# Router logits from the turned attention sums, with centred router weights folded into the output weights

### Which function is being tuned?

```
attn   = softmax(causal(clip(Q @ K.T)) / sqrt(24)) @ V         # (B, S, 256)
x      = layernorm(x + attn @ W_O)                             # no scale, no shift
logits = x @ Wg                                                # (B*S, 8)
probs  = softmax(logits);  topk_p, topk_i = top_k(probs, 2)
y      = sum over the two of topk_p * (relu(x @ W1[e] + b1[e]) @ W2[e] + b2[e])
x      = layernorm(x + y)
```

### Which lines change?

With A the attention output, r = x + A W_O and Wc = Wg with each column's mean over the 256 rows taken off, the logits are rstd * (r Wc) = rstd * (x Wc + A (W_O Wc)). So:

- `gm`, the first job of the prologue: ones times `wgate` gives the column sums; VectorE centres `wgate` and copies it into eight free columns of `wkr`. The `kr` job, which runs over the tokens anyway, then yields x Wc in rows of `kr_part` (now two buffers). `wgate` is loaded ahead of `wkr` on the same queue.
- `wt` and `wg`, in the body of batch 0 at units 10 and 14: W_O is turned, and W_O Wc goes to `wgo`.
- `lg` reads the turned attention output (`attn_t`) as it stands for `wo`, with `wgo` in place of `wgate`, and adds x Wc by two more matmuls. The `x1t` jobs, four a batch with their ScalarE copies, are gone. rstd comes in by one more multiplication ahead of the router's exponential.
- The plan: the late jobs stand in another order, rstd and norm 8 units later, route to positions 6 units sooner; the tail has its steps on tiles 0 to 8 and not 0 to 11, and one `lg` stands in the last body.

```diff
-PLAN = [dict(at=[0, 2, 10, 12], wo=[4, 8, 14, 16], ot=[6, 18]),
-        dict(x1t=[0, 2, 10, 12], lg=[4, 8, 16, 18], ot=[6, 14], x_t=[20, 22]),
-        dict(rk=[0], x_t=[2, 4], c_t=[8, 10], kr=[12, 16, 18], ot=[6, 14]),
+PLAN = [dict(at=[0, 2, 12, 14], wo=[8, 10, 22], lg=[4, 16, 20], ot=[6, 18]),
+        dict(wo=[0], lg=[2], ot=[6, 14], rk=[18], x_t=[20, 22]),
+        dict(x_t=[2, 4], c_t=[8, 10], kr=[12, 16, 18], ot=[6, 14]),
-RSTD_AT, NORM_AT, ROUTE_AT, EXP_AT, GATES_AT, POS_AT = 20, 22, 44, 46, 47, 50
+RSTD_AT, NORM_AT, ROUTE_AT, EXP_AT, GATES_AT, POS_AT = 28, 30, 38, 40, 41, 44
+WG_JOBS = {10: ("wt", 0), 14: ("wg", 0)}
-LAST_JOBS = {3 * PER_G + 16: ("at", 0), 3 * PER_G + 18: ("at", 1)}
+LAST_JOBS = {3 * PER_G + 16: ("at", 0), 3 * PER_G + 18: ("at", 1), 3 * PER_G + 20: ("lg", 0)}
-PROLOGUE = [("x_t", 0), ("x_t", 1), ("x_t", 2), ("x_t", 3), ("c_t", 0), ("kr", 0), ("c_t", 1), ("kr", 1),
+PROLOGUE = [("gm", 0), ("x_t", 0), ("x_t", 1), ("x_t", 2), ("x_t", 3), ("c_t", 0), ("kr", 0), ("c_t", 1), ("kr", 1),
-        ("tile", 0), ("ot", 7), ("norm", 0),
-        ("tile", 1), ("at", 2), ("at", 3),
-        ("tile", 2), ("wo", 2), ("wo", 3),
-        ("tile", 3), ("x1t", 0), ("x1t", 1), ("norm", 1),
-        ("tile", 4), ("lg", 0),
-        ("tile", 5), ("lg", 1), ("x1t", 2), ("x1t", 3),
-        ("tile", 6), ("route", 0), ("lg", 2),
-        ("tile", 7), ("rk", 0), ("gates", 0), ("lg", 3),
-        ("tile", 8), ("place", 0), ("route", 1),
-        ("tile", 9), ("rk", 1), ("gates", 1), ("send", 0),
-        ("tile", 10), ("place", 1),
-        ("tile", 11), ("send", 1)]
+        ("tile", 0), ("lg", 1), ("ot", 7), ("norm", 0),
+        ("tile", 1), ("at", 2), ("at", 3), ("route", 0),
+        ("tile", 2), ("lg", 2), ("rk", 0), ("gates", 0),
+        ("tile", 3), ("wo", 2), ("wo", 3), ("lg", 3),
+        ("tile", 4), ("norm", 1), ("route", 1),
+        ("tile", 5), ("rk", 1), ("gates", 1), ("place", 0),
+        ("tile", 6), ("send", 0),
+        ("tile", 7), ("place", 1),
+        ("tile", 8), ("send", 1)]
-SCATTERS_FROM = 10
+SCATTERS_FROM = 8
...
+                    elif kind == "gm":
+                        pe.wait_ge(s_wkr, 16 * 2)
+                        pe.wait_ge(s_setup, 2)
                         for dt in range(DT):
+                            mm = nc.tensor.matmul(misc[:, 0:QUAD], ones[:], wgate[:, dt, :],
+                                                  start=dt == 0, stop=dt == DT - 1)
...
                     elif kind == "lg" and n % 2 == 0:
-                        pe.wait_ge(taken["x1t"], b * 4 + n + 2)
+                        pe.wait_ge(taken["at"], b * 4 + n + 2)
                         for m in range(2):
                             for dt in range(DT):
                                 to = QUAD * (2 * m + dt)
-                                mm = nc.tensor.matmul(misc[to:to + QUAD, 0:2 * P], wgate[:, dt, :],
-                                                      attn_t[:, m, dt, :], start=True, stop=True)
+                                nc.tensor.matmul(misc[to:to + QUAD, 0:2 * P], wgo[:, dt, :],
+                                                 attn_t[:, m, dt, :], start=True, stop=dt > 0)
+                        for m in range(2):
+                            to, of = QUAD * 2 * m, QUAD * (n + m)
+                            mm = nc.tensor.matmul(misc[to:to + QUAD, 0:2 * P], ident[:, of:of + QUAD],
+                                                  kr_part[:, b % 2], start=False, stop=True)
...
+                act.wait_ge(s_zero, 1)
+                act.dma_start(wgate[:, :, 0:E], wg.rearrange("(t p) n -> p t n", p=P)).then_inc(s_wkr, 16)
                 act.wait_ge(s_zero, 2)
                 act.dma_start(wkr[:, :, DH:DH + DR], w_kr.rearrange("(t p) n -> p t n", p=P)).then_inc(s_wkr, 16)
...
+                    step(nc.vector.tensor_tensor(dlt[:, ts], top[:, ts], top[:, ts, 0:1].to_broadcast(sh), ALU.subtract))
+                    dve.wait_ge(s_rstd, part(b, h))
+                    nc.vector.tensor_tensor(dlt[:, ts], dlt[:, ts], rstd[:, ts].to_broadcast(sh),
+                                            ALU.mult).then_inc(s_dexp, 1)
...
```

More of the change, by code:

```diff
@@ L147 @@
 SCORES_AT, PROJ_RING_AT, HOLDER = score_ring()
-ACT_TAKES = ("x_t", "c_t", "v", "at", "x1t")
-LATE = ("at", "wo", "x1t", "lg", "rk")
+ACT_TAKES = ("x_t", "c_t", "v", "at", "wt")
+LATE = ("at", "wo", "lg", "rk")
 NEXT = ("x_t", "c_t", "kr", "v")
-JOBS = {"proj": 8, "ot": 8, "at": 4, "wo": 4, "x1t": 4, "lg": 4, "rk": 1, "x_t": 4, "c_t": 2,
+JOBS = {"proj": 8, "ot": 8, "at": 4, "wo": 4, "lg": 4, "rk": 1, "gm": 1, "wt": 1, "wg": 1, "x_t": 4, "c_t": 2,
         "kr": 3, "v": 4}
-PROLOGUE = [("x_t", 0), ("x_t", 1), ("x_t", 2), ("x_t", 3), ("c_t", 0), ("kr", 0), ("c_t", 1), ("kr", 1),
+PROLOGUE = [("gm", 0), ("x_t", 0), ("x_t", 1), ("x_t", 2), ("x_t", 3), ("c_t", 0), ("kr", 0), ("c_t", 1), ("kr", 1),
             ("proj", 0), ("kr", 2), ("proj", 1)]
@@ L159 @@
 TAIL = [("pv", 0), ("wo", 0), ("pv", 1), ("wo", 1), ("pv", 2), ("acc", 7),
-        ("tile", 0), ("ot", 7), ("norm", 0),
-        ("tile", 1), ("at", 2), ("at", 3),
-        ("tile", 2), ("wo", 2), ("wo", 3),
-        ("tile", 3), ("x1t", 0), ("x1t", 1), ("norm", 1),
-        ("tile", 4), ("lg", 0),
-        ("tile", 5), ("lg", 1), ("x1t", 2), ("x1t", 3),
-        ("tile", 6), ("route", 0), ("lg", 2),
-        ("tile", 7), ("rk", 0), ("gates", 0), ("lg", 3),
-        ("tile", 8), ("place", 0), ("route", 1),
-        ("tile", 9), ("rk", 1), ("gates", 1), ("send", 0),
-        ("tile", 10), ("place", 1),
-        ("tile", 11), ("send", 1)]
-TAIL += [step for k in range(PLAN_STAGES) for step in (("tile", 12 + k), ("plan", k))]
-TAIL += [("tile", n) for n in range(12 + PLAN_STAGES, LOOP_START)]
-TAIL_ACC = (("at", 2), ("wo", 2), ("x1t", 0), ("lg", 0), ("x1t", 2), ("lg", 2), ("lg", 3))
-SCATTERS_FROM = 10
[4 rows of a table added]
+        ("tile", 4), ("norm", 1), ("route", 1),
[3 more added lines that the diff above has]
+        ("tile", 8), ("send", 1)]
+TAIL += [step for k in range(PLAN_STAGES) for step in (("tile", 9 + k), ("plan", k))]
+TAIL += [("tile", n) for n in range(9 + PLAN_STAGES, LOOP_START)]
+TAIL_ACC = (("ot", 7), ("at", 3), ("rk", 0), ("wo", 3), ("rk", 1))
+SCATTERS_FROM = 8
 def banks_before(sequence):
@@ L347, in layer @@
         latent = sb("latent", [P, S], where=A)
-        kr_part = sb("kr_part", [P, QUARTER], where=A)
+        kr_part = sb("kr_part", [P, 2, QUARTER], where=A)
+        ones = sb("ones", [P, P], where=A)
+        wgo = sb("wgo", [P, DT, QUAD], where=A)
         kr = sb("kr", [P, S], where=A)
@@ L358, in layer @@
         gate_all = sb("gate_all", [P, TOPK, TILES], where=A)
+        wo_t = attn_t[:].rearrange("p i t n -> p (i t n)")[:, 0:DT * D].rearrange("p (t n) -> p t n", t=DT)
         total = p_sb[:].rearrange("p a b (t d) -> p a (b t) d", d=D)
@@ L459, in body @@
                         x_in_load(b + 1, 3)
-                sp.wait_ge(s_zero, 1)
+                sp.wait_ge(s_zero, 3)
                 sp.dma_start(wup[0:LAT, :, :, 0:DH].rearrange("p g j d -> p (g j) d"),
@@ L468, in _ @@
                 sp.dma_start(wo[:], w_o.rearrange("(t p) n -> p t n", p=P)).then_inc(s_later, 16)
-                sp.wait_ge(s_zero, 3)
-                sp.dma_start(wgate[:, :, 0:E], wg.rearrange("(t p) n -> p t n", p=P)).then_inc(s_later, 16)
                 sp.dma_start(tri[:], c_tri.rearrange("a p n -> p a n")).then_inc(s_later, 16)
@@ L621, in job @@
                             mm = nc.tensor.matmul(misc[:, i * QUARTER:(i + 1) * QUARTER],
-                                                  sel[:, 2 * (n - 1) + i, :], kr_part[:], start=True, stop=True)
+                                                  sel[:, 2 * (n - 1) + i, :], kr_part[:, b % 2], start=True, stop=True)
                     elif kind == "v":
@@ L652, in job @@
                                                       start=dt == 0, stop=dt == DT - 1)
-                    elif kind == "x1t":
-                        pe.wait_ge(s_x1, b * 8 + 2 * n + 2)
+                    elif kind == "gm":
+                        pe.wait_ge(s_wkr, 16 * 2)
+                        pe.wait_ge(s_setup, 2)
                         for dt in range(DT):
-                            for t in range(2):
-                                mm = nc.tensor.transpose(misc[:, (dt * 2 + t) * P:(dt * 2 + t + 1) * P],
-                                                         z[:, b % 2, 2 * n + t, dt * P:(dt + 1) * P], ident[:])
+                            mm = nc.tensor.matmul(misc[:, 0:QUAD], ones[:], wgate[:, dt, :],
+                                                  start=dt == 0, stop=dt == DT - 1)
+                    elif kind == "wt":
+                        for nt in range(DT):
+                            for kt in range(DT):
+                                mm = nc.tensor.transpose(misc[:, (nt * DT + kt) * P:(nt * DT + kt + 1) * P],
```

(61 more changed lines are left out.)

### What did one profiled run look like?

The page is one execution under the profiler, slowest core; times in us unless marked ns, Lnnn a source line. Parts: engine busy times, 40 slices in busy tenths (PEclk is TensorE's granted clock), DMA queues, the critical chain, the costliest instruction groups (busy, mean ns, idle before and its releaser), DMA issues.

```text
span 827.4 us, 19775 instructions
## 1 busy us (share of the span) xinstructions
PE 750.9 (91%) x5787; PEld 432.6 (52%) x5788; DVE 477.8 (58%) x1466; ACT 465.5 (56%) x882; POOL 320.5 (39%) x445
## 2 busy tenths in 40 slices
PE   6898999999999999999999789999999999999930
PEld 3322333433333433333433224888999999999920
DVE  2565566687666787665687886356543333332334
ACT  2768667568658558668557674333434343434308
POOL 2132122042546041546141574235655443344435
PEclk9999999999999999999999999999999999999975
DMA  6002800010103010103010115477999888888758
GB/s 164 1 2 73 285 2 1 1 53 26 52 8 122 1 53 27 44 10 103 1 42 12 46 40 181 122 210 179 263 274 259 216 216 206 216 206 214 163 135 300
DMA packets 74253, 93.69 MB, mean 113 GB/s; under 512 B 9696, under 2 KB 53568, under 8 KB 74048
## 3 DMA queue, kind: packets, MB, share of 16 engines
q1 hardware_dynamic: 59488, 73.77, 28.6%
q0 software_dynamic: 13296, 17.83, 11.7%
q10 hardware_dynamic: 1392, 1.12, 0.5%
HBM read 65.30 MB, written 27.41 MB: 112 GB/s over the span
## 4 chain that ended last, share of the span: by engine, by line
PE 74%; DVE 9%; ACT 6%; issue 4%; POOL 3%; DMA 2%; SPq 1%; DVEq 0%; ACTq 0%; POOLq 0%
PE scores L699 16%; PE scores L784 14%; PE scores L795 14%; PE acc L719 11%; ACT p_sb L835 5%; PE misc L650 3%; PE scores L633 3%; DVE p_sb L1127 2%; PE misc L627 2%; PE scores L772 2%; PE misc L638 2%; PE misc L607 1%; DVE fst L1332 1%; POOL expert_in_scratch L1368 1%; PE misc L621 1%
## 5 line engine op out<-in xcount | busy, mean ns | idle before, releaser
L835 ACT ACTIVATE p_sb<-scores 128x1024 f32<-128x1024 f32 (+3 forms) x384 | 295.3, 816 | 143.8 <-PE scores L699 143.7
L1127 DVE TENSOR_SCALAR p_sb<-p_sb 128x1024 f32<-128x1024 f32 (+3 forms) x384 | 227.0, 604 | 109.0 <-ACT p_sb L835 105.6
L1349 POOL TENSOR_SCALAR_AFFINE_SELECT p_sb<-p_sb 128x256 f32<-128x256 f32 x256 | 111.8, 449 | 312.9 <-DVE p_sb L1127 312.9
L699 PE MATMUL scores<-heads 32*128 32x512 f32 (+3 forms) x1536 | 178.1, 532 | 22.3 <-ACT p_sb L835 19.4
L1401 POOL DMA_INDIRECT x_scratch<-x_in,dest x71 | 110.3, 1553 | 149.6 <-DMA x_scratch<-x_in,dest 68.7
L936 ACT ACTIVATE x_t<-scores,b_t 128x128 f32<-128x128 f32 x284 | 81.0, 368 | 147.8 <-PE scores L784 132.2
L719 PE MATMUL acc<-p_sb,v_aug 128*17 128x512 f32 (+3 forms) x1536 | 161.0, 491 | 0.0
L784 PE MATMUL scores<-x_t,w_sb 128*128 128x128 f32 x1136 | 138.6, 275 | 0.4 <-ACT x_t L927 0.4
L795 PE MATMUL scores<-w_sb,x_t 128*128 x568 | 134.5, 380 | 0.2 <-ACT x_t L936 0.2
L784 PEld LDWEIGHTS scores<-x_t,w_sb 128*128 128x128 f32 x1136 | 132.5, 192 | 0.7 <-ACT x_t L927 0.6
L1280 DVE TENSOR_TENSOR x_t<-scores,b_sb 128x256 f32<-128x256 f32 x71 | 30.2, 425 | 152.5 <-PE scores L795 119.1
(11 more groups left out here) (168 smaller groups left out, 549.6 us busy)
## 6 DMA issues: line engine op xcount, KB each, us to landing
w_sb<-in_L_ffn_W_dram SPq DMA_DIRECT2D x79, 512.0 KB, 7.5
kr<-expert_in_scratch SPq DMA_DIRECT2D x36, 130.0 KB
latent<-expert_in_scratch SPq DMA_DIRECT2D x35, 130.0 KB
x_scratch<-z SPq DMA_DIRECT2D x4, 1024.0 KB, 4.5
p_sb<-x_scratch SPq DMA_DIRECT2D x8, 512.0 KB, 7.7
out_dram<-p_sb SPq DMA_DIRECT2D x8, 512.0 KB, 3.2
x_in<-in_L_attn_x_dram SPq DMA_DIRECT2D x12, 256.0 KB, 3.4
z<-in_L_attn_x_dram SPq DMA_DIRECT2D x3, 1024.0 KB, 5.4
```

Of the source, the lines that this page charges most:

```text
L699: mm = nc.tensor.matmul(scores[:, SCORES_AT[b, u + j // 2] % S_SLOTS, j % 2, o:CHUNK], heads[rows, g % 2, 1, kt * P:(kt + 1) * P], heads[r ...
L835: nc.scalar.activation(p_sb[:, u % P_SLOTS, :, o:CHUNK], scores[:, SCORES_AT[b, u] % S_SLOTS, :, o:CHUNK], ACT.Exp, scale=SCALE).then_inc( ...
L1127: nc.vector.tensor_scalar(pp, pp, EXP_LO, EXP_HI, ALU.max, ALU.min).then_inc(s_clip, 1)
L1349: nc.gpsimd.affine_select(out=pp, in_=pp, compare_op=ALU.is_ge, fill=0.0, base=0, pattern=[[0, 2], [1, P]], channel_multiplier=-1).then_in ...
```

### How fast was the old version?

| what | value |
|---|---|
| median of 3 runs | 828.99 us (828.78 to 832.24) |
| the profiled execution: time, span | 829.1 us, 827.4 us |
| TensorE matmul busy | 750.9 us, 91% of the span |
| VectorE, ScalarE, GpSimd busy | 477.8, 465.5, 320.5 us |
| 0 to 12 us: TensorE busy | 6.47 us |
| 250 to 370 us (about one body): TensorE, VectorE, ScalarE busy | 115.04, 85.98, 80.28 us of 120 |
| 510 to 530, 530 to 550, 550 to 580 us: TensorE busy | 18.23, 18.74, 27.96 us |
| 580 to 790 us (expert stage): TensorE busy | 210.00 us of 210 |

### Did it help?

The edit cost 0.8% of the run time.

The changed kernel takes 836.83 us (834.59 to 837.51, 6 runs) where the kernel before takes 828.88 us (828.49 to 832.59, 6 runs). The ratio is 1.008, 95% interval 1.0056 to 1.0104: slower, by some 7 to 8 us. The profiled execution has a span of 834.5 us, against 827.4.

The account below looks back on a forecast made before the run. TensorE was taken to bound the attention batches and the expert stage. The terms +2.0 (start), +0.7 (batch 0), -3.3 (bodies), -1.3 and -1.5 (tail) sum to -3.4, so 825.6 us, range 821.5 to 830.

Parts of the forecast that it names:

- start, to the first scores: Prologue: token transposes start near 7.5 us behind `gm`, which waits for `wkr`; +2.0 us, passed on whole.
- body 0: Attention batch 0: the added `wt` and `wg` jobs cost some 0.7 us.
- bodies 1 to 3: Attention bodies: four `x1t` jobs fewer each, two larger `lg` jobs; about -1.1 us a body, -3.3 in all.
- tail, to turn 10: Tail: -1.3 us for `x1t` jobs gone and `lg` grown, -1.5 for logits not waiting for the norm.
- the logits no longer wait for the norm: Tail: part of TensorE's 5.1 us idle from 510 to 580 us was `x1t` waiting for the norm; -1.5 us.
- the jobs that go: Tail: four `x1t` jobs go and `lg` grows; -1.3 us.
- my sentence on the other side: Exponentials pace the bodies, VectorE's routing is late for `rk`: about 834 us; slower was given 0.10.
- the four turning jobs of a body: Attention bodies: removing four `x1t` jobs, at 0.3 to 0.66 us each, is worth 1.2 to 2.6 us a body.
- the larger logits jobs: Attention bodies: two larger `lg` jobs, with two more matmuls on eight, take back 0.4 to 0.5 us a body.
- the lower bound: Attention bodies: a job costs 0.3 us where exponentials set the pace, from pairs at 2.36 and 2.64; four give 1.2.
- The 0.7 for `wt` and `wg`: Attention batch 0: these two added jobs cost some 0.7 us.
- The wait for the first rows: After the attention stage: the wait for last scatters and first row loads moves along and gains nothing.

Follow-up runs that it names:

- the first pair: The changed kernel against the kernel before, in the runs made ahead of the follow-up edits: 836.83 us against 828.88, ratio 1.008.

### Why was the prediction wrong?

The prediction was 825.6 us, 0.4% faster, in a range of 821.5 to 830. Measured were 836.83 us against 828.88, a ratio of 1.008.

By parts of the sum, in the profiled executions (the delay against the kernel before, us; the last two columns are the changed kernel with rstd and the norm of the tail put one tile sooner and its route and ranking one tile later, and with the tail's steps on their old tiles):

| part | forecast | changed kernel | rstd and norm sooner | old tiles |
|---|---|---|---|---|
| start, to the first scores | +2.0 | +1.49 | +3.07 | +2.18 |
| body 0 | +0.7 | +0.69 | +0.71 | +0.71 |
| bodies 1 to 3 | -3.3 | +4.09 (3.2 of it half clock) | +2.67 (1.7 of it half clock) | +0.99 |
| tail, to turn 10 (the eleventh expert tile) | -2.8 | +0.86 | -6.65 | -2.79 |
| sum | -3.4 | +7.13 | -0.20 | +1.09 |

The changed kernel is 10.5 us off the forecast: 4.2 in the bodies' work, 3.7 in the tail, 3.2 in a half clock that the sum didn't have, and -0.5 at the start.

**The main cause of the loss: a late rstd with one tile of cover, in the tail.** In the changed order, GpSimd's rstd of the last half batch stands behind the scattered add of an expert tile, and the norm, the route and the ranking job (it counts the tokens of each expert) follow at once. The statistics were ready at 540.3 us; rstd began at 545.8, the norm at 547.8, and TensorE, which had run out of work at 546.1, stood still until 551.5. Then it ran at half clock and a tile took 6.0 us where 3.7 is the rule. With rstd and norm put one tile sooner, and the route and ranking one tile later, TensorE waited 0.15 us, the stretch from tile 0 to turn 10 fell from 52.18 to 44.67 us, and the ratio to the kernel before fell from 1.008 (1.0056 to 1.0104) to 0.9982 (0.9961 to 1.0003). So this order alone is worth the whole loss of 7 to 8 us. It isn't the only loss, as the table shows: without it the tail gains 6.65 us, and the start, the bodies and the half clock use that up. With the ranking job alone put two tiles later the ratio stayed at 1.0082: the wait then showed on ScalarE, whose copy of the next rows stood behind the router's exponential. Which half of the edit that helped does the work, rstd sooner or the route later, is not shown.

The prediction said of the tail that the logits no longer wait for the norm, and gave that 1.5 us, with 1.3 for the jobs that go. The second was if anything too small: with the wait gone TensorE's busy time from tile 0 to turn 10 was 43.74 us where the kernel before has 46.25, 2.5 less, one `lg` job of about 0.9 us having moved into the last body. The first was the failed step. It priced the dependence that goes, and put the new, denser order at nothing. With the tail's steps left on their old tiles the tail did get 2.8 us shorter, the size that the forecast had (2.1 of it busy time and 0.7 idle, where it gave 1.3 and 1.5); with the denser order it got 0.9 longer. The data dependence was gone from the logits, but not from the order: on VectorE the norm still stands ahead of the route, and the new multiplication by rstd ahead of the one-hots. The Trainium skill, "PSUM — Partial Sum Buffer", section "Engine vs sequencer instructions", says that "ScalarE/VectorE/GpSimdE queues are strict FIFO"; the traces here agree, with rstd 5.5 us behind its ready statistics. The price was there to be read in the profile before: rstd of this half stood behind such an add there too (statistics ready at 530.0 us, rstd at 535.2), and the norm waited 3.8 us for it, but six tiles stood between the norm and its ranking job. The change left one. I had named such a wait in my sentence on the other side ("the denser tail makes VectorE's routing late for `rk`", about 834 us), and gave slower a chance of only 0.10.

**The bodies: a removed job was taken at the price of a paid one.** The prediction gave the four turning jobs of a body 1.2 to 2.6 us and the larger logits jobs 0.4 to 0.5 against it, -1.1 net. Measured was +0.2 to +0.3 a body without half clock (125.75 us against 125.5), and +0.5 in the last, which also got an `lg` job. Leaving the four jobs out of the kernel before, with nothing in their place, moved a body by 0.17 us and the whole by a ratio of 1.0007 (0.9984 to 1.003). The failed step is the lower bound: two pairs of units that were compared, 2.36 and 2.64 us apart, differed not only by a job but in how wide the matmuls between them are (the multiplication by V took 0.41 us in the one and 1.05 in the other). The like pairs stood in the same trace: with a turning job at 184.98 and 187.13 us the scores' starts are 2.36 and 2.37 us apart, and in the changed kernel the same pairs without it 2.36 and 2.37, with waits of 0.67 and 0.88 us for the exponentials in the job's place. And where time did come free (0.93 us, most of it a wait for the norm), TensorE lost it six units later, waiting 0.98 us for VectorE. A TensorE that is 96% busy in a body was not the one that set its length here.

**The start was near in size, in part by luck.** Forecast was that the transposes start 2.0 us later behind the centring job and that all of it is passed on. They started 2.9 us later, since the job's own 0.85 us stood at nothing in the sum, and the first scores came 1.5 us later in the first pair, 2.2 to 3.1 in the four other profiles with the job in front. What varies is the first multiplication by the down weights: the same four matmuls took 1.88 to 2.94 us in these five, and 2.99 in the kernel before. With the job behind the transposes the first scores came at 20.10 us, 1.9 sooner than with it in front and that multiplication alike. The 0.7 for `wt` and `wg` measured 0.69.

**The clock was not in the sum.** In body 1 the changed kernel lost 3.2 us to a stretch of half clock (3.36 us added, against 0.20 in body 2, with the same work and the same wait). TensorE had stood still for 2.0 us at unit 42 just ahead of it. The wait is not new: the kernel before has one of 1.6 us at unit 54, and moving the positions sooner moved it (+1.66 us at the one unit, -1.64 at the other). With the routing back at its old units the ratio was 1.0074, no better. Five profiled kernels have the same bodies: the half clock came in body 1 in two, in body 3 in two, and in one nowhere. In body 3 it began both times at unit 38, ahead of unit 42, behind waits of 0.46, 0.67 and 0.88 us only, and once more at unit 86 behind the same three. Nor is it of the changed order alone: the kernel before with its turning jobs left out had it from 22.4 to 36.1 us, in body 0. But it is no rare accident either. All six executions of the changed kernel had a mean granted clock of 0.971 to 0.977 (the profiled one 0.973), 40 executions of the kernel before 0.975 to 0.982, and 12 with rstd and norm sooner in the tail 0.971 to 0.982. So a loss of the order of 3 us was in most executions of the changed kernel (an estimate: five of the six have the profiled one's clock or less); where it falls, and what brings it about, stays open. The Trainium skill, "TensorE: Matmul & The Clock Gate", Part 1, says that "the default state is throttled, and activity releases the throttle"; the traces agree at the end, where TensorE's last matmul ends at 792.4 us in the kernel before and the clock is at 0.50 (1.2 GHz) from 796.3 us on. It also says that how many matmuls run cold at a kernel's start varies from run to run; the 1.88 to 2.94 us for the same four matmuls at the start agree. The half clock in the tail is another matter: it came with the wait of 5 us in all four profiled kernels that had one (6.8 us long in three, 3.4 in the one with the ranking job later), and in neither of the two where the wait was gone or short.

**The wait for the first rows** was forecast to move along and gain nothing. It was 1.4 us ahead of tile 1 in the kernel before, and no profiled kernel with the change has it. That helped; why it went wasn't tried.

### What carries over to other kernels?

When a change takes a data dependence away, go through the fixed order of every engine between the old producer and the old consumer: a step that nobody needs any more still blocks what stands behind it, and a step that waits on another pipeline (here a scattered add) passes that wait to everything behind. Price a removed job only by like pairs in the same trace, with and without it, and look for the engine that TensorE will wait for when it comes sooner. When a schedule is packed tighter, count how many tiles of cover each slow chain loses: here six tiles became one. And check a forecast by its parts: the same pair of kernels has a tail 0.9 us longer and, after one edit, 6.65 shorter, which the two totals alone don't tell.

### What did the runs show of the hardware that was not expected?

- A wait can cost TensorE more than its length: the clock fell to 1.2 GHz within the 5.4 us still stand in the tail and stayed there for 5.6 us after it, worth 2.6 us more. A stretch of half clock in a body, behind a still stand of 2.0 us, added 3.2 us, while waits of 2.0 us in bodies 2 and 3 of the same execution had none behind them. And it also began behind waits of 0.46, 0.67 and 0.88 us, so in a body the length of one wait doesn't tell whether it comes.
- A small load's place in its queue shows at its consumer: with one more 8-column load ahead of it, the `wkr` weights came 0.7 us later (7.52 against 6.86 us), though the queue's issue takes 0.48.
- The scattered add and rstd on GpSimd: rstd began 1.0 us after the add (544.78 to 545.78), but the engine's wait ahead of the add was 5.5 us. The engine was not busy, only blocked.
